# Column scan of a metaformer kernel: one full-precision product per block instead of three split ones

### What does this kernel compute?

```
Wc = conv_w[:, :, 0, 4]
def step(prev, x_i):
    y = jnp.einsum('oc,nch->noh', Wc, prev) + conv_b[None, :, None]
    y = jnp.where(y >= 0, y, prelu_a * y)
    cur = y + x_i
    return (cur, cur)
x = jnp.moveaxis(feature, 3, 0)                                 # 7 columns
_, fwd_rest = jax.lax.scan(step, x[0], x[1:])                   # 6 steps forth
fl = jnp.concatenate([x[0:1], fwd_rest], axis=0)
_, bwd_rest = jax.lax.scan(step, fl[-1], fl[:-1], reverse=True) # 6 steps back
```

### What does the change do?

Each 128 x 128 block is one fp32 matmul that reads the column straight from S; matrix and column are no longer split. The next half-step's matmuls wait for the tiles of the column one by one. The add on GpSimd goes to VectorE. ScalarE takes over the high half of each weight piece. The matrix is loaded earlier, and the first half-step stands right behind the feed-forward, in banks 0 to 3, with the last chunk's normalisation (in bank 7, and with sums formed on TensorE rather than GpSimd) woven into the first two half-steps. The order of half-steps is otherwise the same.

```diff
 def scan_tensor(pe):
-    def step(half, i, w, n):
-        pe.wait_ge(cur_ready[half], i + 1)
+    def step(half, i, src, w, n):
+        once = isinstance(n, int)
+        if once and n == 0:
+            before = None
+        elif once and n == LEAD:
+            pe.wait_ge(normed, normed_by(N_LAST))
+            before = None
+        else:
+            before = n - 1 if once and n in (1, 2 * STEPS - 1) else n - 2
         for o in range(CT):
             dst = banks[scan_bank(half, o)][:, 0:HN]
             for ct in range(CT):
-                for k, (w, v) in enumerate(((wch, curh), (wch, curl), (wcl, curh))):
-                    mm = nc.tensor.matmul(dst, w[:, ct, o * P:(o + 1) * P], v[:, half, ct, :],
-                                          start=ct == 0 and k == 0, stop=ct == CT - 1 and k == 2)
+                if o == 0 and before is not None:
+                    pe.wait_ge(scan_next, before * CT + (ct + 1))
+                mm = nc.tensor.matmul(dst, wraw[:, ct, o * P:(o + 1) * P], column(S, ct, half, src),
+                                      start=ct == 0, stop=ct == CT - 1)
             mm.then_inc(scan_sum[half], 1)
+            if once and n == 0 and o == 1:
+                pe.wait_ge(x2_ready, NCH)
+                ln_mean_direct(pe, N_LAST, lambda ct: X[:, ct, ds((NCH - 1) * TC, TC)], LAST_BANK)
+            if once and n == 1 and o == 1:
+                ln_spread(pe, N_LAST, LAST_BANK)
...
-    ln_mean(pe, N_LAST)
-    pe.wait_ge(wc_split, 2)
+    pe.wait_ge(wc_loaded, 16)
+    pe.wait_ge(normed, normed_by(N_LAST - 1))
     scan_steps(pe, step, begin, end)
...
 def scan_gpsimd(pool_eng):
-    def step(half, i, w, n):
-        for o in range(CT):
-            pool_eng.wait_ge(prelu_pos, n * CT + (o + 1))
-            p = pos[:, half, o, :]
-            nc.gpsimd.tensor_tensor(p, p, column(S, o, half, w), ALU.add).then_inc(scan_add, 1)
...
 def scan_vector(dve):
+        def step(half, i, src, w, n):
+            def add(o):
+                dve.wait_ge(prelu_pos, n * CT + (o + 1))
+                p = pos[:, half, o, :]
+                nc.vector.tensor_tensor(p, p, column(S, o, half, w), ALU.add).then_inc(scan_add, 1)
...
+            for o in range(CT):
+                add(o)
+                if o >= 1:
+                    following(o - 1)
+                if once and n == 0 and o == 1:
+                    ln_centre(dve, N_LAST, xchunk(NCH - 1), LAST_BANK)
+                if once and n == 1 and o == 1:
+                    ln_apply(dve, N_LAST, schunk(NCH - 1), LAST_BANK)
+            following(CT - 1)
...
-            m = n * 2 + (1 if isinstance(n, int) and n == 0 else 2)
-            for o in range(CT - 1):
-                next_column(o)
-            dve.wait_ge(scan_sum[half], i * CT + CT)
-            dve.wait_ge(scan_next, n * CT + (CT - 1))
-            parts(m, half, w, 0, CT - 1)
-            next_column(CT - 1)
-            dve.wait_ge(scan_next, n * CT + CT)
-            parts(m + 1, half, w, CT - 1, CT).then_inc(cur_ready[half], 1)
...
-        dve.wait_ge(wc_loaded, 16)
-        nc.vector.tensor_copy(wch[:], wraw[:]).then_inc(wc_split, 1)
-        dve.wait_ge(wc_split, 1)
-        nc.vector.tensor_tensor(wcl[:], wraw[:], wch[:].bitcast(F32), ALU.subtract).then_inc(wc_split, 1)
-        dve.wait_ge(wc_split, 2)
-        parts(0, 0, 0, 0, CT).then_inc(cur_ready[0], 1)
-        ln_centre(dve, N_LAST, xchunk(NCH - 1))
```

More of the change, by code:

```diff
@@ L176, in metaformer_kernel @@
     xlo = at("xlo", 0, [P, CT, TOK], F32R)
[L177 to L181, removed]
+    wraw = at("wraw", oW, [P, CT, 4, C], F32)[:, :, 0]
     pos = at("pos", oW + 30720, [P, 2, CT, HN], F32)
@@ L270, in ln_mean, with ln_mean_direct, ln_var_direct @@
         nc.tensor.matmul(banks[b][:, 0:TC], mean_w[:], SQ[:, 0, :], start=True, stop=True).then_inc(mean_ready, 1)
-    def ln_mean_direct(pe, n, src):
+    def ln_mean_direct(pe, n, src, b=0):
         pe.wait_ge(normed, n + 1)
         for ct in range(CT):
-            mm = nc.tensor.matmul(banks[0][:, 0:TC], mean_w[:], src(ct), start=ct == 0, stop=ct == CT - 1)
+            mm = nc.tensor.matmul(banks[b][:, 0:TC], mean_w[:], src(ct), start=ct == 0, stop=ct == CT - 1)
         mm.then_inc(mean_ready, 1)
-    def ln_var_direct(pe, n):
+    def ln_var_direct(pe, n, b=0):
         pe.wait_ge(squared, n + 1)
@@ L282, in ln_var_direct @@
             for ct in range(CT):
-                mm = nc.tensor.matmul(banks[0][0:TT, VAR + i:VAR + i + 1], SQ[:, ct, i * TT:(i + 1) * TT], mean_w[:, 0:1],
+                mm = nc.tensor.matmul(banks[b][0:TT, VAR + i:VAR + i + 1], SQ[:, ct, i * TT:(i + 1) * TT], mean_w[:, 0:1],
                                       start=ct == 0, stop=ct == CT - 1)
@@ L640, in metaformer_kernel @@
     x1_ready = sem("x1_ready")
-    cw_loaded, cw_turned, cw_kept, wc_stored, wc_loaded, wc_split = (
-        sem("cw_loaded"), sem("cw_turned"), sem("cw_kept"), sem("wc_stored"), sem("wc_loaded"), sem("wc_split"))
+    cw_loaded, cw_turned, cw_kept, wc_stored, wc_loaded = (
+        sem("cw_loaded"), sem("cw_turned"), sem("cw_kept"), sem("wc_stored"), sem("wc_loaded"))
     x_first = sem("x_first")
@@ L1215, in ffn_vector @@
         chunk(NCH - 1, True, False)
-    cur_ready = [sem("cur_ready0"), sem("cur_ready1")]
     scan_sum = [sem("scan_sum0"), sem("scan_sum1")]
     prelu_pos, prelu_neg = sem("prelu_pos"), sem("prelu_neg")
-    scan_add, scan_next, scan_hi = sem("scan_add"), sem("scan_next"), sem("scan_hi")
+    scan_add, scan_next = sem("scan_add"), sem("scan_next")
+    scanned = [sem("scanned0"), sem("scanned1")]
     xc_kept, d_split = sem("xc_kept"), sem("d_split")
     sraw_loaded, shared_split, xc_ready = sem("sraw_loaded"), sem("shared_split"), sem("xc_ready")
+    shared_hi = sem("shared_hi")
     STEPS = 2 * (W - 1)
@@ L1231, in scan_steps @@
         for i in range(LEAD):
-            step(0, i, i + 1, i)
             begin(i)
-        with eng.Fori(0, turn - LEAD) as s:
-            step(1, s, s + 1, s * 2 + LEAD)
-            step(0, s + LEAD, s + (LEAD + 1), s * 2 + (LEAD + 1))
+            step(0, i, i, i + 1, i)
+        begin(LEAD)
+        step(1, 0, 0, 1, LEAD)
+        with eng.Fori(0, turn - LEAD - 1) as s:
+            step(0, s + LEAD, s + LEAD, s + (LEAD + 1), s * 2 + (LEAD + 1))
             between(0, s)
+            step(1, s + 1, s + 1, s + 2, s * 2 + (LEAD + 2))
+        n = 2 * (turn - LEAD) + LEAD
+        step(0, turn - 1, turn - 1, turn, n - 1)
+        between(0, turn - LEAD - 1)
         with eng.Fori(0, LEAD) as s:
-            n = 2 * (turn - LEAD) + LEAD
-            step(1, s + (turn - LEAD), s + (turn - LEAD + 1), s * 2 + n)
-            step(0, s + turn, s * -1 + (turn - 1), s * 2 + (n + 1))
+            step(1, s + (turn - LEAD), s + (turn - LEAD), s + (turn - LEAD + 1), s * 2 + n)
+            step(0, s + turn, s * -1 + turn, s * -1 + (turn - 1), s * 2 + (n + 1))
             between(1, s)
@@ L1244, in scan_steps @@
             n = 2 * turn + LEAD
-            step(1, s + turn, s * -1 + (turn - 1), s * 2 + n)
-            step(0, s + (turn + LEAD), s * -1 + (turn - 1 - LEAD), s * 2 + (n + 1))
+            step(1, s + turn, s * -1 + turn, s * -1 + (turn - 1), s * 2 + n)
+            step(0, s + (turn + LEAD), s * -1 + (turn - LEAD), s * -1 + (turn - 1 - LEAD), s * 2 + (n + 1))
             between(2, s)
@@ L1249, in scan_steps @@
             end(i - (STEPS - LEAD))
-            step(1, i, STEPS - 1 - i, STEPS + i)
+            step(1, i, STEPS - i, STEPS - 1 - i, STEPS + i)
     N_LAST = 3 * NCH - 1
     ND0 = 3 * NCH
-    DBANK = 7
+    LAST_BANK = 7
+    DBANK = 1
     def scan_bank(half, o):
-        return (1 - half) * CT + o
+        return half * CT + o
     def column(t, o, half, w):
@@ L1268, in step @@
                 for ct in range(CT):
-                    for k, (w, v) in enumerate(((wch, curh), (wch, curl), (wcl, curh))):
-                        mm = nc.tensor.matmul(dst, w[:, ct, o * P:(o + 1) * P], v[:, half, ct, :],
-                                              start=ct == 0 and k == 0, stop=ct == CT - 1 and k == 2)
+                    if o == 0 and before is not None:
+                        pe.wait_ge(scan_next, before * CT + (ct + 1))
+                    mm = nc.tensor.matmul(dst, wraw[:, ct, o * P:(o + 1) * P], column(S, ct, half, src),
+                                          start=ct == 0, stop=ct == CT - 1)
                 mm.then_inc(scan_sum[half], 1)
+                if once and n == 0 and o == 1:
[3 more added lines that the diff above has]
+                    ln_spread(pe, N_LAST, LAST_BANK)
         def begin(i):
-            if i == 0:
-                ln_var(pe, N_LAST)
-                ln_spread(pe, N_LAST)
+            if i == 1:
+                ln_var_direct(pe, N_LAST, LAST_BANK)
         def end(i):
@@ L1295, in step, with piece @@
                 nc.scalar.activation(neg[:, half, o, :], bank, ACT.Relu, bias=ncbias[:, o:o + 1], scale=-1.0).then_inc(prelu_neg, 1)
```

(93 more changed lines are left out.)

### Where does the old version spend its time?

One profiled execution on the slowest core, in us unless ns is written; L12 is line 12 of the kernel. 1 busy time (PEld: TensorE's weight loads), 2 busy tenths in 40 slices (PEclk: granted clock), 3 DMA queues, 4 the chain that ended last, 5 costly groups with the idle time before them and its releaser, 6 DMA issues.

```text
span 1848.8 us, 26334 instructions
## 1 busy us (share of the span) xinstructions
PE 1675.3 (91%) x9448; PEld 1601.2 (87%) x9448; DVE 1257.0 (68%) x1792; ACT 458.4 (25%) x710; POOL 352.5 (19%) x246
## 2 busy tenths in 40 slices
PE   5978879899999997778778999999999999999996
PEld 4765757899999997778768999999999999999995
DVE  5988987777777775999977767745444455554453
ACT  2233233233343332343333223211111110101110
POOL 1232222222222212454452223010000000000000
PEclk7767677899999998898779888899999999999998
DMA  7335121000000000100000000020100111110698
GB/s 181 87 89 141 29 89 36 6 1 0 0 0 0 0 0 23 40 18 12 0 1 18 19 35 17 18 92 23 45 23 23 45 42 56 40 46 23 61 110 61
DMA packets 110794, 71.64 MB, mean 39 GB/s; under 512 B 74212, under 2 KB 102806, under 8 KB 110486
## 3 DMA queue, kind: packets, MB, share of 16 engines
q1 hardware_dynamic: 105943, 70.87, 17.5%
q10 hardware_dynamic: 4800, 0.09, 0.2%
HBM read 56.70 MB, written 16.19 MB: 39 GB/s over the span
## 4 chain that ended last, share of the span: by engine, by line
PE 74%; DVE 15%; issue 7%; ACT 2%; POOL 1%; DVEq 0%; ACTq 0%; POOLq 0%
PE bank L1445 33%; PE bank L1117 9%; PE bank L1107 9%; PE bank L1533 4%; PE bank L1270 4%; PE bank L779 3%; DVE S L1356 2%; PE bank L276 2%; DVE curh L356 2%; PE bank L1486 2%; PE bank L763 2%; PE bank L319 1%; PE bank L283 1%; PE bank L742 1%; DVE hh L1634 1%
## 5 line engine op out<-in xcount | busy, mean ns | idle before, releaser
L1445 PE MATMUL bank<-xhi,kwl 128*128 (+1 forms) x1024 | 349.5, 341 | 0.0
L1445 PE MATMUL bank<-xlo,kwh 128*128 (+1 forms) x1024 | 348.6, 340 | 0.0
L1445 PE MATMUL bank<-xhi,kwh 128*128 (+1 forms) x1024 | 348.3, 340 | 0.2 <-DVEq L1887 0.2
L1828 DVE TENSOR_TENSOR prod<-sgk,bank 128x392 f32<-128x392 f32 x128 | 71.9, 562 | 267.5 <-ACT sgk L1813 267.5
L1813 ACT ACTIVATE sgk<-bank 128x392 f32<-128x392 f32 x128 | 63.7, 498 | 531.7 <-PE bank L1787 289.0
L1445 PEld LDWEIGHTS bank<-xhi,kwh 128*128 128x128 f32 x1024 | 192.7, 188 | 0.5 <-issue 0.5
L1445 PEld LDWEIGHTS bank<-xlo,kwh 128*128 128x128 f32 x1024 | 192.5, 188 | 0.0
L1445 PEld LDWEIGHTS bank<-xhi,kwl 128*128 128x128 f32 x1024 | 192.2, 188 | 0.0
L1117 PE MATMUL bank<-HH,wq 128*128 128x392 f32 x512 | 184.4, 360 | 5.2 <-DVE HL L1182 5.2
L1107 PE MATMUL bank<-XH,wq 128*128 128x392 f32 x512 | 172.3, 344 | 3.1 <-DVE XH L962 3.1
L1117 PE MATMUL bank<-HL,wq 128*128 128x392 f32 x512 | 174.2, 340 | 0.0
(11 more groups left out here) (211 smaller groups left out, 3478.9 us busy)
## 6 DMA issues: line engine op xcount, KB each, us to landing
cwraw<-in_L_conv_conv_w SPq DMA_DIRECT2D x16, 576.0 KB, 3.9
kraw<-in_L_ffn_w_gate SPq DMA_DIRECT2D x16, 512.0 KB, 3.4
kraw<-in_L_ffn_w_up SPq DMA_DIRECT2D x16, 512.0 KB, 4.5
y_d<-XC SPq DMA_DIRECT2D x8, 784.0 KB, 3.9
fin<-y_d SPq DMA_DIRECT2D x8, 784.0 KB, 8.8
out<-fin SPq DMA_DIRECT2D x32, 196.0 KB, 11.9
X<-in_x SPq DMA_DIRECT2D x12, 392.0 KB, 6.3
raw<-in_L_ffn_up_kernel SPq DMA_DIRECT2D x8, 512.0 KB, 5.4
```

The costliest lines, as they stand in the source:

```text
L1445: mm = nc.tensor.matmul(dst, w(t), v(t), start=t == 0 and k == 0, stop=t == n - 1 and k == 2)
L1828: nc.vector.tensor_tensor(prod[:, f, :], sgk[:, f, :], banks[2 + f][:, 0:TC], ALU.mult).then_inc(k_prod, 1)
```

### How fast was the old version?

| what | value |
|---|---|
| time, median of 3 runs | 1860.11 us (1857.03 to 1861.59) |
| the profiled execution's own time | 1850.64 us |
| its span | 1848.8 us |
| PE / DVE / ACT / POOL busy, whole span | 91% / 68% / 25% / 19% |
| last feed-forward matmuls end | about 719.9 us |
| first and last start of a scan matmul | 730.7 and 943.2 us |
| in 770 to 850 us: PE / DVE / ACT / POOL busy | 61.07 / 77.26 / 31.30 / 39.83 us |
| granted TensorE clock in 770 to 850 us | 0.88 |
| granted TensorE clock in 900 to 943 us | 0.73 |

### What was predicted before the run?

TensorE was to bound the scan at about 6.2 us a half-step instead of 8.85, ending it at 877 to 880 us instead of 943: 63 us less, 3 us kept for throttling, giving 1800 us (1783 to 1835).

### Faster or slower?

Slower: a run takes 4.8% more time than it did.

| | before | after |
|---|---|---|
| time, median | 1859.93 us | 1948.33 us |
| ratio, 95% interval | | 1.0482 (1.0463 to 1.0500) |
| span of the profiled execution | 1848.8 us | 1945.5 us |
| feed-forward's end to the last start of a scan matmul | 223.3 us | 314.4 us |
| PE / DVE busy in 770 to 850 us | 61.07 / 77.26 us | 80.00 / 27.91 us |

The kernel became 4.8% slower. The scan alone takes 91.1 us more, of 96.7 us by which the two profiled spans differ. Of the 5.6 us left, 0.7 us lie ahead of the scan and 4.9 us behind it; they were not looked into.

What follows compares the result with a forecast made beforehand.

Steps and rivals of the forecast that it cites:

- one of 224 columns costs 2 x 0.19 = 0.38 us: Scan: a full-precision product, scaled from a packed one of 392 columns, costs 0.38 us; 16 of them 6.1 us.
- the strided read: Scan matmuls: TensorE reads columns 28 bytes apart at 2.1 ns each; half-step 15 us, kernel 1990 us; slower given 0.13.
- VectorE, not TensorE, as the limit of before: Scan before: VectorE busy 77.26 of 80 us sets the pace; without splits it needs about 5 us a half-step.
- TensorE as the new limit with its clock near 1.0: Scan after: TensorE limits at about 6.2 us a half-step, granted clock near 1.0 instead of 0.88 or 0.73.
- The start: Scan start: first half-step at about 720 us; last chunk's normalisation holds the third until about 741 us.
- What follows a half's last product hides behind the other half: Scan, each half-step: two ScalarE parts, add and next column, about 2.5 us, are hidden by the other half.

### Why was the prediction wrong?

**Main cause.** TensorE reads the moving operand, a column whose elements lie 28 bytes apart, at 1.79 ns an element. An fp32 product of 224 of them shows as two records, and each cost 0.40 us instead of 0.19 us. The scan has 24 half-steps (one step for one half of the images), each of 16 products or 32 records, so that is 24 x 32 x 0.21 = 161 us more than forecast. The same kernel with the products reading packed data of another tensor took 1791.7 us against 1948.3 us, and with a packed copy of each column, and all of the computation, it took 1796.3 us. Both lie within the forecast range of 1783 to 1835 us, so this one term carries the miss.

**The step that failed** is "one of 224 columns costs 2 x 0.19 = 0.38 us". It was scaled from a packed product, and only the number of columns was scaled; the address pattern was not. The measured product cost 0.80 us, so the half-step was 12.8 us long rather than 6.2 us, longer than the 8.85 us of before. With packed columns a full-precision product is as cheap as forecast: 0.188 us a record. The Trainium skill's page "FP8 and Floating Point Precision", section "TensorE Precision Notes", says that true FP32 takes four passes. The two records of 0.188 us are 3.4 times as long as one fp32r product of 0.11 us, which is near four but short of it; no run here shows the passes themselves.

**The evidence against the strided read was of another kind.** The forecast named the strided read as the strongest way to a slower kernel and gave slower 13%, because a weight load with columns 36 bytes apart had lasted 190 ns, like the packed ones. At 1.79 ns each its 128 columns would have needed 229 ns. So the duration that a load's record shows did not carry over to the moving operand; whether loads pay the price elsewhere was not tried. The better warning was in VectorE's rows: 672 strided elements copied in 1.42 us, 2.1 ns each. The same copy on packed data, in the same trace, took 0.98 us for 1568 elements in seven cases of eight, 0.62 ns each:

```profile
L356 DVE TENSOR_SCALAR xhi<-D x8: 976/977/1514, 947.7 to 1197.2; 128x1568 fp32r<-128x1568 f32 x4, 128x1568 f32 x4
```

So the trace of before held one engine that pays for a distance of 28 bytes. Taken as TensorE's pace, VectorE's 2.1 ns gave 1990 us, off by 2% from the 1948 us measured, where the forecast was off by 8%. That it came so near is in part luck: it is another engine's pace, and no run here shows that the two have one cause.

**VectorE, not TensorE, as the limit of before: right.** Without the splits VectorE fell from 77.26 to 27.91 us of 80. That comparison flatters, as 6.2 half-steps fit into the 80 us instead of 9.0; at the pace of the kernel with packed copies it is 59.28 us of 80, 4.5 us a half-step, where 5 us had been forecast. There the half-step fell from 8.85 to 6.0 us. The next-column operation went from 0.82 to 0.61 us, and the adds took 0.57 us.

**TensorE as the new limit with its clock near 1.0: right.** In the kernel after, TensorE is busy for all of 314.4 us from the feed-forward to the last scan product, with ScalarE waiting for it. From 770 to 850 us the granted clock was 1.00 where it had been 0.88. That the clock is full is no sign of speed here, as each record still takes 0.40 us. Nor does a strided operand always leave it full: with one-pass bf16 products, 28 bytes apart in one half and 4 in the other, the granted clock was 0.66 over the same 80 us, at 73.03 us busy.

**The start: right.** The first scan product follows the feed-forward at once (720.6 us), instead of 11 us later. The forecast held that the last chunk's normalisation keeps the second half waiting until about 741 us, and that the scan ends at 877 to 880 us. With packed reading the second half's first products stood at about 741 us (16 records of 0.19 us behind the first half's at 737.8 us), and the last product of the scan at 877.5 us. In the kernel after, the slow products of the first half hold the second until about 753 us.

**What follows a half's last product hides behind the other half: right.** This is the chain of two ScalarE parts, add and next column. With packed reading TensorE was busy for 80 of 80 us (770 to 850 us), even with ScalarE's copies added to that chain.

### What carries over to other kernels?

Cost a matmul by its columns and by how far apart the moving operand's columns lie in memory: scaling from a packed product holds only for a packed operand. Where another engine has room, let it leave a packed copy: four ScalarE copies of 0.61 us a half-step bought 6.8 us of TensorE. When a change moves an engine from idle to the limit, an assumption about its unit cost is multiplied by every instruction (768 records here), so that is the one to be measured before the rest is built on it.

### What did the runs show of the hardware?

- The price of the moving operand grows with the distance between its columns up to 16 bytes and not beyond: fp32 records of 224 columns came 0.19, 0.20, 0.30 and 0.40 us apart with 1, 2, 3 and 4 floats from column to column, and 0.40 us with 5, 6 and 7. A price of 1.79 ns for each 16-byte piece touched fits all seven. With 2 floats a record is hardly longer than packed.
- At 28 bytes it did not depend on the element type or on TensorE's clock: bf16 products also came 0.40 us apart, at a granted clock of 0.50 and of 1.00 alike, where those 4 bytes apart took 0.19 us at 0.50.
- The profile counts this time as busy: PE stood at 80 of 80 us with 202 records of the kernel after and with 425 of the packed one. The sign of it is the distance from record to record, and 143.6 us of idle time before the kernel after's weight loads that wait for nothing the profile shows ("issue").
